# Nine more dummy products in TensorE's waits of the first two heads, and the shared weights' load one head earlier

### Which function is being tuned?

```python
x = x + tanh(g_xattn[0]) * attention(layernorm(x), ctx, ctx)   # 8 heads over the 256 rows of each batch
                                                               # entry: softmax over 512, then times ctx
y = layernorm(x)
gate  = y @ Wg + bg                                            # 8 logits, the best 6 kept, softmax
share = silu(y @ Ws_up + bs_up) @ Ws_down + bs_down
routed = sum_e w_e * ((silu(y @ Wgate_e + bgate_e) * (y @ Wup_e + bup_e)) @ Wdown_e + bdown_e)
x = x + tanh(g_ffn[0]) * (routed + share)
```

### Which lines change?

Four constants and two lines of `plan()`. Five more fills stand in the slots of heads 0 and 1: one before score 2 of head 0, three before score 0 of head 1, one before its score 1. Four more stand ahead of the first probability product. The fills beyond slot 94, which were dropped before, are no longer listed. The shared weights' load is issued ahead of the restacked operands of head 6 (counted from 0) and no longer ahead of those of head 7.

```diff
+TURN_FILLS = 4
 WARM = 22
-FILLS = (20, 38, 0, 30, 7, 13, 1, 53, 16, 4, 57, 2, 121, 66, 104, 175, 135, 218, 203, 241, 179, 276)
+FILLS = (0, 1, 2, 2, 4, 4, 4, 4, 5, 7, 13, 16, 20, 30, 38, 53, 57, 66)
 ROWS_AT = (4, 4)
 SMALL_LD = 8
-SUP_LD = 7
+SUP_LD = 6
 EXP_LD = 16
...
     seq = [x for s in slots for x in s]
+    at = seq.index(("probT", 0, 0))
+    seq[at:at] = [("fill",)] * TURN_FILLS
```

### Where does the old version spend its time?

How to read it: one execution, slowest core, us unless ns; L and a number is a source line. 1 busy time by engine, 2 the same in 40 slices (tenths; PEclk the granted TensorE clock), 3 DMA queues, 4 the chain that set the end, 5 groups by cost and what they waited for, 6 DMA issues and landing times. The chain is left out here.

```text
span 225.9 us, 3440 instructions; the slowest of 8 cores (223.9 to 225.9 us)
## 1 busy us (share of the span) xinstructions
PE 216.9 (96%) x1202; PEld 150.4 (67%) x1202; DVE 110.4 (49%) x205; ACT 114.9 (51%) x200; POOL 141.3 (63%) x134
## 2 busy tenths in 40 slices
PE   7979999999999999999998999999999999999993
PEld 3346643454563553887786888888888888888882
DVE  3677655685777613542963665124224314304404
ACT  4987887985799993536532433333333333333000
POOL 5488757885769997406568398665665665566110
PEclk9985799999999999999999999999999999999999
DMA  6456483434438006999990000000000000000004
GB/s 120 125 182 177 93 252 64 107 75 108 107 99 259 34 3 154 249 268 344 286 266 19 1 3 0 0 0 0 3 0 0 0 3 0 0 0 1 3 0 186
DMA packets 15577, 20.28 MB, mean 90 GB/s; under 512 B 2684, under 2 KB 8856, under 8 KB 15560
## 3 DMA queue, kind: packets, MB, share of 16 engines
q1 hardware_dynamic: 15560, 20.06, 32.1%
HBM read 13.68 MB, written 1.05 MB: 65 GB/s over the span
## 5 line engine op out<-in xcount | busy, mean ns | idle before, releaser
L710 DVE TENSOR_REDUCE negmax<-ps_s 128x1 fp32r<-128x512 f32 x64 | 42.1, 686 | 19.0 <-PE ps_s L881 18.7
L514 POOL TENSOR_TENSOR arena<-probs,arena 128x512 fp32r<-128x512 f32 x30 | 39.2, 1311 | 15.2 <-ACT arena L638 15.2
L638 ACT ACTIVATE arena<-probs 128x512 fp32r<-128x512 f32 x30 | 18.9, 632 | 54.5 <-PE ps_t L823 19.8
L600 ACT ACTIVATE probs<-ps_t 128x512 f32<-128x512 f32 x64 | 36.4, 596 | 11.0 <-PE ps_t L902 10.4
L519 POOL TENSOR_TENSOR arena<-hv,arena 128x512 fp32r<-128x512 f32 x16 | 21.0, 1311 | 25.6 <-DVE arena L808 25.6
L881 PE MATMUL ps_s<-arena 96*128 96x512 f32 x64 | 32.9, 515 | 1.1 <-DVE negmax L710 0.7
L902 PE MATMUL ps_t<-arena 97*128 97x512 f32 x64 | 28.8, 453 | 1.4 <-ACT arena L592 0.9
L492 POOL TENSOR_TENSOR sdn_raw<-probs 128x512 f32<-128x512 f32 x16 | 20.4, 1278 | 7.4 <-ACT probs L600 5.2
L881 PEld LDWEIGHTS ps_s<-arena 96*128 96x128 f32 x64 | 13.4, 209 | 16.6 <-DVE negmax L710 10.7
L821 PE MATMUL ps_t<-xt,arena 128*128 128x512 f32 (+1 forms) x64 | 23.6, 368 | 0.5 <-ACT hv L657 0.5
L821 PE MATMUL ps_s<-xt,arena 128*128 128x512 f32 (+1 forms) x64 | 23.4, 365 | 0.1
(11 more groups left out here) (165 smaller groups left out, 405.7 us busy)
## 6 DMA issues: line engine op xcount, KB each, us to landing
arena<-arena SPq DMA_DIRECT2D x81, 64.0 KB, 2.0
probs<-in_L_ffn_Wgate SPq DMA_DIRECT2D x5, 512.0 KB, 10.2
probs<-in_L_ffn_Wup SPq DMA_DIRECT2D x5, 512.0 KB, 11.2
probs<-in_L_ffn_Wdown SPq DMA_DIRECT2D x5, 512.0 KB, 11.3
xa<-in_x SPq DMA_DIRECT2D x4, 256.0 KB, 4.3
ct<-in_ctx SPq DMA_DIRECT2D x4, 256.0 KB, 4.5
sup_raw<-in_L_ffn_Ws_up SPq DMA_DIRECT2D x1, 1024.0 KB, 6.8
sdn_raw<-in_L_ffn_Ws_down SPq DMA_DIRECT2D x1, 1024.0 KB, 10.9
```

Of the source, the lines that this page charges most:

```text
L514: gp.tensor_tensor(shaped(w_slot(u)[:, 1, :], src), src, shaped(w_slot(u)[:, 0, :], src).bitcast(F32), ALU.subtract).then_inc(wlo_rdy, 1)
L600: nc.scalar.activation(probs[:, g % 2, h % HG, c, :], ps_t[c % 2][:], ACT.Exp).then_inc(t_free, 1)
L638: nc.scalar.activation(shaped(w_slot(u)[:, 0, :], src), src, ACT.Copy).then_inc(whi_rdy, 1)
L710: v.tensor_reduce(negmax[:, h % 2, c:c + 1], ps_s[c % 2][:], axis=AX.X, op=ALU.max, negate=True)\
```

### How fast was the old version?

| | before |
|---|---|
| time, median of 3 runs | 228.38 us (228.34 to 230.12) |
| profiled execution: time; span of its slowest core, core 1 | 227.77 us; 225.9 us |
| spans of the 8 cores | 223.9 to 225.9 us |
| busy: PE, DVE, ACT, POOL | 96%, 49%, 51%, 63% |
| granted TensorE clock of core 1, 8 to 14 us | 1.00 |
| 14 to 20, 20 to 25, 25 to 29 us | 0.58, 0.50, 0.98 |
| load of the shared weights, issue to landing | 6.8 us |
| a restacked operand, 64 KB, issue to landing | 2.0 us |

### What happened to the run time?

Change in run time: +1.4%.

The changed kernel takes 231.98 us (median, 231.58 to 232.31), the kernel before 228.71 us in the same rounds: ratio 1.0136, 95% interval 1.0103 to 1.0168. It is slower by 3.3 us, where 226.4 us was forecast.

The account below looks back on a forecast made before the run. The prediction took TensorE, busy 96% of the span, as the pacing engine: 228.4 us, less 2.5 us for the clock kept, plus 0.5 us for late operands, gives 226.4 us, between 225.3 and 228.0 us.

Parts of the forecast that it names:

- I take off 0.5 us: At head 6: the moved load delays its restacked operands, which a faster TensorE asks for sooner; 0.5 us of the gain lost.
- the landing time of 6.8 us: Shared weights' load in the DMA queue: taken to need 6.8 us to land, with restacked operands standing behind it.
- The 1.0 us wait on core 5: On core 5, ahead like core 3: a score product waited 1.0 us for restacked operands queued behind the shared weights' load.
- they delay almost nothing: Before head 1 and the first probability product: three added products cover a 0.66 us wait, four cover 0.89 us.
- they hold the clock: First 30 us: filling TensorE's waits can buy the clock, avoiding the 1.2 GHz stretch that lasts until about 25 us.
- The sum's condition: The summed time of 226.4 us holds if all cores keep their clock, since the slowest counts.
- The 2.5 us estimated for core 1: No low stretch: ten microseconds of half-speed products, less waits for reductions and exponentials showing again, gain about 2.5 us.
- time saved here mostly survives to the end: Early gain reaches the kernel's end: core 3 lost less clock than core 1 and ended 2.0 us earlier.
- The named way to a slower kernel: Clock falls before 14 us; four products cost 1.7 us against a 0.89 us wait: 229.2 us; slower by over 1%: 0.04.

### Why was the prediction wrong?

**The main cause.** The kernel got slower because the 1 MB load of the shared weights was issued ahead of head 6's restacked operands, in the same DMA queue. Head 6's first score product waited 2.8 to 4.2 us for them on five of eight cores, and on all five the granted clock fell to 0.50, so that the products behind the wait went at half speed. Moved alone, without any added product, the load gives 232.69 us against 228.26 us (ratio 1.0149); put back behind head 6's operands, with the nine products kept, the kernel takes 229.52 us (ratio 1.0032). The changed kernel has 1.0136. Moved two heads further back instead, the load makes head 8 wait (3.1 to 7.5 us, 234.82 us).

On the clock behind a wait, the Trainium skill, "TensorE: Matmul & The Clock Gate", section "HAM oscillation — how this bites in real kernels", says that a long wait for a DMA between products makes the next ones start at the low clock. The trace agrees on two of the five cores, 4 and 7, where the first product behind the wait was already slow (0.79 us for 0.50); on the other three the clock fell only about 1 us after the wait had ended.

**The step that failed: "I take off 0.5 us" for head 6's operands behind the load.** The mechanism was named, and its size was wrong by a factor of 12: on the slowest core, core 4, it measured 4.19 us of waiting and 1.82 us of half-speed products after it. This accounts for that core: it ended at 225.6 us before, was 1.3 us earlier at the shift product of head 4 with the change (27.37 against 28.63 us) and then lost 6.0 us, which makes 230.3 us, and it ended at 230.5 us.

Two things were at hand and not used. First, the time to spare. In the kernel before, core 3, which left the low clock early, asked for head 6's operands at 30.14 us, and the place ahead of them in its queue came at 22.36 us:

```profile
30.14 0.50 PE L881 MATMUL ps_s<-arena 96*128 96x512 f32 x1
```

```profile
22.36 1.81 SPq L376 DMA_DIRECT2D arena<-arena  x3
```

That is 7.8 us. In the changed kernel the load was issued at 23.45 us on core 4, and a core without low clock asked at 30.3 us, 6.9 us later. At its old place, ahead of head 7's operands, the load had 10 to 12 us, and only one of the eight cores waited there, 0.64 us. Second, the spread: the landing time of 6.8 us was that of one core. On the eight cores of the kernel before it was already 6.2 to 9.4 us, and in the changed kernel 6.5 to 9.7 us; the five cores with 8.1 us or more are the five that waited 2.8 to 4.2 us. The slowest core sets the time, so the long landings count, not a typical one.

On the order in a queue, the Trainium skill, "DMA: Bandwidth & Descriptors", section "Queues, rings and completion order", says that each DMA engine takes the descriptors of one issuing engine's ring in order, but that a later one may finish its write before an earlier one. The trace agrees: on core 4 the six operands behind the load took 5.4 to 7.2 us to land, against a median of 2.1 us, and four of them landed before the load itself.

**A row read wrongly.** The 1.0 us wait on core 5 of the kernel before was taken for head 7's, whose operands stand right behind the load. By its place in the timeline it was head 8's, with head 7's operands and ten small loads in between:

```profile
42.04 0.50 PE L881 MATMUL ps_s<-arena 96*128 96x512 f32 x1 [0.99 <-DMA arena<-arena]
```

Head 8's operands landed in the usual time; they were issued late, from 36.79 us on, where core 1 began at 35.66 us. The last three issues for head 7 had taken 3.38 us on core 5 and 1.82 us on core 1. So a delay in this queue reaches further than the next head.

**What the nine products do: borne out, but for one core.** That they delay almost nothing held: head 1's first score starts 3.69 to 3.79 us after head 0's on the eight cores before and 3.69 to 3.78 us with the change, the first probability product 6.75 to 6.96 us before and 6.74 to 6.95 us with it. That they hold the clock held on seven of eight cores: it stayed at 1.00 up to 29 us, while core 5 fell from 1.00 at 14 to 20 us to 0.54 at 20 to 25 us in spite of them. More runs say the same: over all the runs that the ratios count, a core's mean clock was 0.997 or more in 45 of 72 cases with the nine products and the load at its old place, and in 12 of 192 in the kernel before. The sum's condition, that all cores keep their clock, was not met.

**What the clock is worth: half borne out.** The 2.5 us estimated for core 1 was near: counted from its first score product, it reached head 4's shift product 2.5 us earlier with the change and 2.2 us earlier with the products alone. But "time saved here mostly survives to the end" failed. With the products alone the latest core was 1.2 us earlier than before at head 4 (27.68 against 28.84 us) and 0.9 us later at head 8 (49.12 against 48.18 us); waits of 0.7 to 2.0 us for operands of heads 7 and 8 on five cores took it back. The three cores that met none ended at 223.8 to 224.5 us; the six cores of the kernel before that met none ended at 223.9 to 225.9 us, on average 1.2 us later in these two executions. So a gain exists on a core that is not stopped by the queue, and the kernel's time doesn't show it.

The kernel before had shown this. The prediction took that rule from one pair of cores, of which core 3 lost less clock than core 1 and ended 2.0 us earlier; but cores 0 and 2 had the same mean clock as core 3, 0.985, and ended at 225.8 and 225.7 us. Cores 3 and 5 both led core 1 at head 4, by 1.8 and 1.7 us. Core 3 met no wait and still led by 1.7 us at head 15; core 5, with its wait of 1.0 us, led by 0.4 us. How far the queue can take a lead away was seen in a kernel without the products and with the load in four quarters ahead of heads 10 to 13: six cores lay 2.2 us apart at head 4 and 0.14 us apart at head 15, and ScalarE then waited about 2 us for the last operands to leave.

**The named way to a slower kernel was not the one.** It was to be an early fall of the clock that doubles the four products' cost, with 229.2 us. The clock held there, and the loss came from the load.

**What stays open.** Whether operands behind the load are late because of the order in the queue or because the engines are full while it flows was not separated: no run sent the load at the same time through another queue. What the nine products would give with the load out of everybody's way isn't measured either: in quarters ahead of heads 10 to 13 it made the queue end later, with the products (231.03 us) and without (229.78 us), and why the arm with them came out slower was not settled.

### What carries over to other kernels?

When a transfer moves in a queue, compute for each thing behind it when it is asked for, less when the transfer was issued, and hold that against the longest landing time on any core, not against the median: here 6.9 us against up to 9.7 us. A faster engine shortens that time to spare, so a change that quickens the consumer and one that burdens its queue are best made and measured one at a time. And a wait is paid twice where the clock falls behind it: 4.19 us here cost 6.0.

### What did the runs show of the hardware?

- The same 1 MB load took 6.1 to 11.6 us to land, by core and run, with eight cores loading at about the same time.
- A 64 KB transfer issued behind such a load took up to 7.2 us, and four of six landed before the load did (31.3 to 32.4 us against 32.85 us).
- The low clock at 14 to 25 us isn't certain without the added products: with the load in quarters and no product added, two of eight cores (5 and 7) had a mean granted clock of 1.000 over the whole span, on the same work of the first heads for which all eight had shown 0.977 to 0.985.
- TensorE's clock fell on one core (0.54 at 20 to 25 us) although both long waits of the first heads were filled; the longest idle stretches in its timeline from 12 to 20 us are 0.39 and 0.32 us long.
